# A graph network kernel: second attention layer's bias added by DVE, transposes a step ahead, sort digits first, own scores early

**Profiler page.** The page is one execution under the profiler, slowest core; times in us unless marked ns, Lnnn a source line. Parts: engine busy times, 40 slices in busy tenths (PEclk is TensorE's granted clock), DMA queues, the critical chain, the costliest instruction groups (busy, mean ns, idle before and its releaser), DMA issues. The chain is left out here.

```text
span 6722.6 us, 95015 instructions
## 1 busy us (share of the span) xinstructions
PE 4236.2 (63%) x20282; PEld 3060.3 (46%) x20282; DVE 4670.8 (69%) x15444; ACT 3415.1 (51%) x8351; POOL 3542.9 (53%) x3386
## 2 busy tenths in 40 slices
PE   5877888888589966655353441666967108991075
PEld 2344566666456644443232221556966106770021
DVE  7788688888877856656565664886467784337786
ACT  0122477777768855545554443775422551115565
POOL 4774466666467767766666774002710660006555
PEclk9999999999889976665555555888989555555566
DMA  6100132333255643435576665998955542225443
GB/s 229 32 0 0 51 97 94 98 100 100 84 171 195 201 134 118 124 112 163 147 164 153 190 193 172 334 337 300 332 197 184 189 161 77 84 81 184 149 152 118
DMA packets 434808, 1008.74 MB, mean 150 GB/s; under 512 B 107516, under 2 KB 112639, under 8 KB 434620
## 3 DMA queue, kind: packets, MB, share of 16 engines
q1 hardware_dynamic: 322100, 853.19, 36.4%
q0 software_dynamic: 107712, 151.92, 10.5%
q10 hardware_dynamic: 4808, 1.72, 0.1%
HBM read 519.97 MB, written 493.43 MB: 151 GB/s over the span
## 5 line engine op out<-in xcount | busy, mean ns | idle before, releaser
L541 POOL DMA_INDIRECT xrow<-T,gidx x588 | 617.0, 1049 | 734.3 <-POOLq L1913 504.4
L541 POOL DMA_INDIRECT r_X<-E,gidxb x392 | 411.4, 1049 | 161.9 <-issue 109.5
L1749 PE MATMUL r_psO<-bias_L_gnn_b_l,ones 1*128 1x512 f32 x200 | 207.1, 1137 | 421.7 <-ACT r_z L1787 421.7
L541 POOL DMA_INDIRECT r_s_cap<-GS,leadslot x2 | 2.0, 1000 | 840.6 <-DMA GS<-r_s_acc 840.6
L1002 PEld LDWEIGHTS psM<-wrel,eT 128*128 128x128 f32 x3136 | 389.2, 199 | 47.2 <-issue 47.2
L1002 PE MATMUL psM<-wrel,eT 128*128 128x128 f32 x3136 | 399.0, 283 | 0.0
L1448 PE MATMUL r_psO<-bias_L_gnn_b_l,ones 1*128 1x512 f32 x400 | 277.4, 779 | 188.8 <-ACT r_xT L1477 188.8
L989 PE MATMUL psX<-mask,X 128*128 128x512 f32 x784 | 370.8, 596 | 7.9 <-DMA X<-in_x_dram,srcidx 6.7
L2272 PE MATMUL r_w_psX<-ownal,mside 128*128 128x4 f32 (+1 forms) x12 | 3.0, 352 | 570.3 <-PEq L2152 566.3
L541 POOL DMA_INDIRECT X<-in_x_dram,srcidx x196 | 207.4, 1058 | 263.6 <-PE psX L989 218.3
L1452 PE MATMUL r_psO<-wsage,r_xT 128*128 128x128 f32 x1600 | 331.4, 327 | 0.0
(11 more groups left out here) (453 smaller groups left out, 15071.6 us busy)
## 6 DMA issues: line engine op xcount, KB each, us to landing
T<-r_lin_out SPq DMA_DIRECT2D x100, 544.0 KB
AS<-r_acc SPq DMA_DIRECT2D x147, 256.0 KB, 3.3
T<-n_tout SPq DMA_DIRECT2D x50, 544.0 KB, 3.8
r_lin_nodes<-T SPq DMA_DIRECT2D x50, 544.0 KB, 6.0
r_s_own<-T SPq DMA_DIRECT2D x100, 272.0 KB, 2.8
T<-r_s_tout SPq DMA_DIRECT2D x100, 272.0 KB, 2.1
r_fin_nodes<-T SPq DMA_DIRECT2D x50, 544.0 KB, 3.7
GS<-r_s_acc SPq DMA_DIRECT2D x98, 264.0 KB, 2.3
```

The lines of the kernel that those rows point to most:

```text
L541: pool.indirect_dma_start(out=dst, out_offset=None, in_=table, in_offset=bass.IndirectOffsetOnAxis(ap=index, axis=0), bounds_check=last, o ...
L1749: t.matmul(psO[i % 2][q][:, :, :], ones[0:1, :], biases["L1_gnn_b_l1"][0:1, :, :], start=True, stop=False)
```

**Timings so far.**

- time, median of 3 runs: 6718.01 us (6711.86 to 6722.97)
- the profiled execution: 6724.06 us, span 6722.6 us
- PE, DVE, ACT, GpSimd busy: 63%, 69%, 51%, 53% of the span
- the sort's count: 69 to 250 us of the span
- the sort's positions: 270 to 711 us
- sum stage of the first GAT layer: 5006 to 5244 us
- gathers and weights of the second: 5244 to 5546 us
- sum stage of the second: 5546 to 6064 us
- gathers of the third: 6064 to 6345 us

**Computes.**

```python
h = (x @ W).reshape(N, H, C)
al_s = jnp.einsum('nhc,hc->nh', h, a_src)
al_d = jnp.einsum('nhc,hc->nh', h, a_dst)
e = jax.nn.leaky_relu(al_s[src] + al_d[dst], NEG_SLOPE)
m = jax.ops.segment_max(e, dst, num_segments=N)
p = jnp.exp(e - m[dst])
z = jax.ops.segment_sum(p, dst, num_segments=N)
alpha = p / (z[dst] + 1e-16)
out = jax.ops.segment_sum(h[src] * alpha[:, :, None], dst, num_segments=N)
```

**Change tried.** In the sort, the count uses four buffers of digits in place of two, and in a pair's turn DVE makes the next pair's digits ahead of the twins and the running counts, which are added last. In the gather blocks of k_ 1 and 2, PE and DVE now compute the part of the weights block that needs the own scores alone. In the sum stages PE does the transposes of step s, then the product of step s-1, with two buffers each for xT and psT. For k_ 1 the bias is no longer written to PSUM by PE with one-row matmuls but added by DVE as it takes the product out of PSUM; for k_ 0 ACT takes it out, a step later. The own scores are copied two steps behind.

```diff
@@ -663,13 +663,13 @@
 
             def tiles(eng, part_):
 
-                for t in range(2):
+                for t in range(4):
                     part_(t, t)
-                with eng.Fori(1, EPP // 2 - 1) as i:
-                    part_(i * 2, 0)
-                    part_(i * 2 + 1, 1)
-                for t in range(EPP - 2, EPP):
-                    part_(t, t % 2)
+                with eng.Fori(1, EPP // 4 - 1) as i:
+                    for k in range(4):
+                        part_(i * 4 + k, k)
+                for t in range(EPP - 4, EPP):
+                    part_(t, t % 4)
 
             with nc.Block() as block:
                 @block.sync
@@ -803,9 +803,9 @@
 
                     def hot(t, par):
                         if isinstance(t, int):
-                            wait(dve, s_hist, t - 1)
+                            wait(dve, s_hist, t - 3)
                         else:
-                            dve.wait_ge(s_hist, t - 1)
+                            dve.wait_ge(s_hist, t - 3)
                         v.tensor_scalar(olo[:, par, :], columns[:, 0:P], lo[:, bass.ds(t, 1)], None, ALU.is_equal)
                         v.tensor_scalar(ohi[:, par, :], columns[:, :], hi[:, bass.ds(t, 1)], None, ALU.is_equal).then_inc(s_hot, 1)
 
...
@@ -836,18 +836,18 @@
 
                     def position(m, par):
                         if not ends(m):
-                            dve.wait_ge(s_run, m + 1)
-                            if not (isinstance(m, int) and m == 0):
-                                dve.wait_ge(s_look, m * 2)
-                            dve.wait_ge(s_cp, m + 1)
-                            v.tensor_tensor(run[:, 1 - par, :], run[:, par, :], psRun[par][:, 0:KH], ALU.add).then_inc(s_cp, 1)
+                            mark_digits(m + 1, 1 - par)
                         dve.wait_ge(s_row, m + 1)
                         if not begins(m):
                             dve.wait_ge(s_twc, m * 2 - 2)
                         v.scalar_tensor_tensor(twin[:, par, 0, :], psQ[par][:, 0:P], key[:, bass.ds(m * 2, 1)], more[:, :], ALU.is_equal, ALU.mult).then_inc(s_tw, 1)
                         v.scalar_tensor_tensor(twin[:, par, 1:3, :], psQ[par][:, 0:2 * P], key[:, bass.ds(m * 2 + 1, 1)], earlier[:, :, :], ALU.is_equal, ALU.mult).then_inc(s_tw, 1)
                         if not ends(m):
-                            mark_digits(m + 1, 1 - par)
+                            dve.wait_ge(s_run, m + 1)
+                            if not (isinstance(m, int) and m == 0):
+                                dve.wait_ge(s_look, m * 2)
+                            dve.wait_ge(s_cp, m + 1)
+                            v.tensor_tensor(run[:, 1 - par, :], run[:, par, :], psRun[par][:, 0:KH], ALU.add).then_inc(s_cp, 1)
                         if not begins(m):
                             dve.wait_ge(s_pos, m - 1)
                         dve.wait_ge(s_tw, m * 2 + 2)
...
+
+            for l in range(2):
+                m = nc.tensor.matmul(psX[:, l * HH:(l + 1) * HH], mside[:, :], score(ownal, SIDE, l, HH), start=True, stop=True)
+            m.then_inc(s_xo, 1)
+
+        def spread_own(dve, ch, s_xo, psX, both, spreadb, es, HH):
+
+            v = nc.vector
+            A = slice(0, EPP)
+
+            def col(t, n):
+                return t.unsqueeze(2).to_broadcast([P, EPP, n])
+
+            for l in range(2):
+                bl = slice(l * HH, (l + 1) * HH)
+                ch.link(v.tensor_tensor(both[:, :, bl], score(ownal, A, l, HH), col(mainend[:, A], HH), ALU.mult))
+                ch.link(v.tensor_tensor(spreadb[:, :, bl], col(sidend[:, A], HH), score(ownal, slice(SIDE, SIDE + 1), l, HH).to_broadcast([P, EPP, HH]), ALU.mult))
+            ch.link(v.tensor_tensor(both[:, :, :], both[:, :, :], spreadb[:, :, :], ALU.add))
+            dve.wait_ge(s_xo, 1)
+            ch.link(v.scalar_tensor_tensor(both[:, EPP - 1, :], psX[:, 0:2 * HH], goes[:, EPP - 1:EPP], both[:, EPP - 1, :], ALU.mult, ALU.add))
+
+            for q in range(2 * HH):
+                at = ch.mark(v.tensor_tensor_scan(spreadb[:, ::-1, q], goes[:, ::-1], both[:, ::-1, q], 0.0, ALU.mult, ALU.add))
+            dve.wait_ge(ch.sem, at)
+            ch.link(v.tensor_tensor(es[:, :, :], spreadb[:, :, 0:HH], spreadb[:, :, HH:2 * HH], ALU.add))
+            ch.link(v.scalar_tensor_tensor(es[:, :, :], es[:, :, :], 0.2, es[:, :, :], ALU.mult, ALU.max))
         for k_ in range(3):
...
                     done = [sb(pre + f"fin_out{i}", [P, TN, D], fp32, c) for i in range(2)]
-                    z = [sb(pre + f"fin_z{i}", [P, TN, D], fp32, c) for i in range(2)]
+                    zz = sb(pre + "fin_z", [P, 2 * TN * D], fp32, c)
+                    z = [zz[:, i * TN * D:(i + 1) * TN * D].rearrange("p (t d) -> p t d", t=TN) for i in range(2)]
                     loaded = names(pre, c, "nodes_loaded0", "nodes_loaded1")
                     x3_loaded = names(pre, c, "x3_loaded0", "x3_loaded1")
                     stored = names(pre, c, "out_stored0", "out_stored1")
                     psR = pb(pre + "fin_psR", [P, 2, D], c)
+                    psX = pb(pre + "fin_psX", [P, 2 * H], c)
+                    both = zz[:, 0:EPP * 2 * HH].rearrange("p (t q) -> p t q", t=EPP)
+                    s_xo, s_sp = own_spread = names(pre, c, "own_crossed", "own_spread")
                     rest_ = names(pre, c, "chain1", "chain1b", "chain2", "chain2b", "var1", "std1", "norm1", "normalized", "added", "var2", "std2", "norm2", "result_ready", "rows_ready")
...
@@ -2214,6 +2262,7 @@
                             for i, k in enumerate(("L3_gnn_gamma", "L3_gnn_beta")):
                                 v.tensor_copy(psR[:, i, :], rows[k][:, :]).then_inc(s_rows, 1)
                             dve.wait_ge(s_rows, 2)
+                            spread_own(dve, Chain(dve, s_sp, 0), s_xo, psX, both, spreadb, es, HH)
 
                             def first_stats(s):
                                 ch1.begin(s)
@@ -2239,38 +2288,33 @@
...
+                        if k_ == 0:
+                            spread_own(dve, ch, s_xo, psX, both, spreadb, es, HH)
+                        for i, m in enumerate((same, goes, lead, trail)):
+                            ch.mark(v.tensor_scalar(pen[:, i, :], m[:, 0:EPP], 1.0, BIG, ALU.subtract, ALU.mult))
 
                         ch.link(v.tensor_tensor(e[:, :, :], xrow[:, :, D:D + HH], spreadb[:, :, HH:2 * HH], ALU.add))
                         ch.link(v.scalar_tensor_tensor(e[:, :, :], e[:, :, :], 0.2, e[:, :, :], ALU.mult, ALU.max))
...
                 tout = [sb(cpre + f"tout{i}", [P, TS, TW], fp32, c) for i in range(2)]
-                psT = pb(cpre + "psT", [P, TS * P], c)
+                psT = [pb(cpre + f"psT{i}", [P, TS * P], c) for i in range(2)]
                 psG = [pb(cpre + f"psG{i}", [P, 2, 512], c) for i in range(2)]
                 psC = pb(cpre + "psC", [P, W], c)
                 loaded = names(cpre, c, "own_loaded0", "own_loaded1")
...
-                            wait(pe, s_ev, s.n)
+                        def transposes(s):
+                            wait(pe, s_ev, free(s, 1))
                             pe.wait_ge(s_avg, s.n + 1)
                             pe.wait_ge(s_self, s.n + 1)
                             for j in range(TS):
-                                t.matmul(psT[:, j * P:(j + 1) * P], mean[s.par][:, j, :], ident[:, :], start=True, stop=False)
-                                m = t.matmul(psT[:, j * P:(j + 1) * P], z[s.par][:, j, :], ident[:, :], start=False, stop=True)
+                                t.matmul(psT[s.par][:, j * P:(j + 1) * P], mean[s.par][:, j, :], ident[:, :], start=True, stop=False)
+                                m = t.matmul(psT[s.par][:, j * P:(j + 1) * P], z[s.par][:, j, :], ident[:, :], start=False, stop=True)
                             m.then_inc(s_tr, 1)
+
+                        def product(s):
                             pe.wait_ge(s_ev, s.n + 1)
                             wait(pe, s_lin, free(s, 1))
                             for j in range(TS):
                                 ps = psG[s.par][:, j // 2, j % 2 * TW:(j % 2 + 1) * TW]
-                                if k_ == 1:
-                                    t.matmul(ps, ones[0:1, :], b2row[0:1, :], start=True, stop=False)
-                                m = t.matmul(ps, xT[:, j * P:(j + 1) * P], wgat[:, k_ + 1, :], start=k_ == 0, stop=True)
+                                m = t.matmul(ps, xT[s.par][:, j * P:(j + 1) * P], wgat[:, k_ + 1, :], start=True, stop=True)
                             m.then_inc(s_out, 1)
 
-                        pipelined(pe, [(carry, 1), (product, 0)])
+                        pipelined(pe, [(carry, 1), (transposes, 0), (product, -1)])
 
                     @block.scalar
                     def _(act):
                         sc = nc.scalar
 
-                        def product(s):
+                        def rectified(s):
```

(54 more changed lines are left out.)

**After the run.** Faster: a run takes 1.6% less time than it did.

The changed kernel takes 6614.85 us (median of 4 runs, 6605.47 to 6623.10), the kernel before 6720.49 us in the same comparison: a ratio of 0.9838 with a 95% interval of 0.9812 to 0.9864.

What follows compares the result with a forecast made beforehand. It took DVE's own work to bound the sort and first sum stage, and a DVE-PE ring the second layer's. Savings 38 + 60 + 13 + 12 + 90 = 213 us gave 6505 us, range 6420 to 6620.

Steps and rivals of the forecast that it cites:

- The count: Sort's count, 181 us: DVE waits for PE to free one of two digit buffers; four give some 143 us, 38 saved.
- The positions: Sort's positions, 441 us: with digits first PE works ahead; a pair costs DVE's own 3.85 us, not 4.5; 60 saved.
- Own scores early: Weights blocks: first 12 us in the second layer, about 4 in the third, move under the gathers; perhaps 13 saved.
- The first layer's sum stage: First layer's sum stage: 238 us, already near DVE's turn; 12 us saved.
- The second layer's sum stage: Second layer's sum stage, 518 us: bias matmuls go, clock varies, 8.6 us a step, 430 us; about 90 saved.
- a ring: Second layer's sum stage: DVE's bias addition waits for PE's product, behind transposes waiting for DVE's z; 7.8 or 10.4 us.

**Why the prediction was right in direction and half in size.**

The forecast was 6505 us (6420 to 6620), 213 us saved; 6614.85 us came out, about 106 saved, 5 us inside the upper edge of the range. That it fell inside is partly luck: the two sum stages gave 137 us less than forecast, and the sort 33 us more. Term by term, by the lengths of the stages in the two traces:

- **The count, 38 us forecast, 49.8 measured.** The reason was right: with two buffers of digits DVE waited 46.3 us in all for PE to free one, with four 1.2 us. PE's pace, put at 0.7 us a tile, is 130.5 / 196 = 0.67 us.
- **The positions, 60 us forecast, 80.9 measured.** With the next pair's digits made first in DVE's turn, PE works ahead: DVE's wait ahead of the running counts fell from 89.6 us to 1.7, and DVE is busy 370 of 385 us. The after side was put at 3.85 us a pair and is 3.93; the before side was mis-sized: a window that left out some pairs was divided by all 98, which gave 4.5 us where the whole stretch of 466.4 us gives 4.76.
- **Own scores early, 13 us forecast, 14.6 measured** (11.0 in the second layer and 3.6 in the third). The part of the weights block that needs the own scores alone moved under the gathers. In the second layer DVE's wait ahead of the weights block fell from 17.83 us to 8.69, and the time from the end of the sum stage to that block stayed 281 us before and 283 after.
- **The first layer's sum stage, 12 us gain forecast, 66.8 us lost. This is the step that failed.** The forecast looked at DVE's turn alone and left out the DMA queue. PE now does a step's transposes ahead of the product of the step before, so that product is taken out of PSUM later. The queue, in order, stands at the store of the product; behind it stands the transfer that keeps DVE's sums, and DVE can't reuse their buffer (68.3 us of waits, up to 4.0 us each, none before). With only the store listed one step later the stage took 206.7 us instead of 309.3 and the kernel 0.9679 of the time before instead of 0.9838. With only the product and its taking out put ahead again the stage took 212.1 us (ratio 0.9703). Either is 30 to 36 us below the 242.5 us of before, more than the 12 forecast. Which edit gives that was not run apart; DVE's waits for ACT ahead of its copy of the own scores, 33.1 us in the kernel before, were 7.6 us with the store later and are missing from the waits with the product ahead.
- **The second layer's sum stage, 90 us gain forecast, 31.5 measured.** The forecast saw a ring, and it is there: DVE's bias addition waits for a product that PE has behind the next transposes, which wait for DVE's z, the scaled rows of that next step. Its DVE side is 4.1 us (4.7 forecast) and its PE side at 1.2 GHz 5.5 us (5.7). What was mis-sized is how much of it runs at 2.4 GHz: 8.6 us a step forecast, 9.7 measured. The mean granted clock of the stage is indeed between the levels, 0.68, but in the steps looked at the high part lies where PE does nothing, as windows of the changed kernel show (start and end in us, length, busy us of PE, PE's weight loads, DVE, ACT and GpSimd with their instructions, granted clock, DMA share, GB/s):

```profile
5699.30:5703.50 4.20, 0.00 (x0) 0.02 (x1) 4.05 (x12) 0.00 (x0) 0.00 (x0) 0.81 0.52 164
5703.50:5706.50 3.00, 2.99 (x14) 3.00 (x15) 0.13 (x1) 0.00 (x0) 0.00 (x0) 0.50 0.12 46
5706.50:5709.00 2.50, 2.46 (x12) 2.26 (x11) 0.00 (x0) 0.69 (x1) 0.00 (x0) 0.56 0.00 0
5709.00:5713.30 4.30, 0.00 (x0) 0.00 (x0) 4.04 (x12) 0.00 (x0) 0.00 (x0) 0.86 0.58 190
```

The clock is at 1.2 GHz (0.50) while PE transposes, begins to rise at the end of the product (0.56), is mostly up in the pause that follows (0.81 and 0.86) and is down again when the next step's transposes begin. The Trainium skill, "TensorE: Matmul & The Clock Gate", section "What's actually happening", says of the gate that the low rate is the default and activity releases it. The trace agrees, with 0.50 early in PE's work and 0.81 to 0.86 only behind it. In this ring the higher clock came too late for the work ahead of it and was gone before the next.

**The main cause of the measured outcome** is the sort: with the sort's edits alone the kernel was 129.4 us faster (ratio 0.9813), more in the median than the whole change gives. That the change gives no more is due to one choice, PE's order: the transposes of a step ahead of the product of the step before. In the first layer it makes the store late and so blocks the queue; in the second it closes the ring. With the product put first in the second layer alone that stage took 231.9 us instead of 481.2 and the kernel 6381 us, 0.9471 of the time before. In the chosen order the bias addition by DVE even costs: with the bias back on PE the stage took 403.9 us. The cures of the two layers were not run together. Undoing own scores early alone was not tried; its 14.6 us are read from the two traces.

**What to carry to other kernels.**

When a part is moved a step back in one engine's list, look up every event that it releases and what stands behind the waiter in each in-order list, the DMA queue's too: a store that waits holds the transfers listed behind it, and with them the buffers that they free. In a software pipeline try the older step's work first on each engine: here that made one stage 97 us shorter and another 249. If a new part waits for the newer step's, draw the ring and price it before anything else. A gain on a path that nothing else shares, such as the sort's, stays to the end; so check a change of several parts by its stages, since one total may hide a gain and a loss of 67 us.

**What the runs showed of the hardware that was not expected.**

The mean granted clock of a stage says little on the speed of its matmuls when PE works in bursts: 0.68 over the second layer's sum stage went with 0.50 to 0.57 under the work, in the three steps looked at. And the clock followed the waits in both layers: when the waits were taken away, with PE's matmuls unchanged, it went from 0.78 to 0.95 and from 0.68 to 0.95, and PE's busy time from 194.5 to 151.5 us and from 259.1 to 165.5. So a wait can cost more than its length. The first layer's stage held 68.3 us of waits for the kept sums and became 102.6 us shorter without them; 30.2 us of the rest were DVE's waits for ACT, which in turn takes PE's product. How much of that came from the slower matmuls was not separated.
